# Slots and logit gaps kept in SBUF, and a pair's slots computed in the turn of its choice

## The chip, the cores and the metric

The kernel runs on one core of a Trainium2 chip. The metric is the device time of one execution in microseconds (us); three executions of the kernel before took 1853.95, 1854.62 and 1857.43 us, median 1854.62. The profile was taken from another execution, of 1852.22 us.

The core's engines run programs of their own and meet through semaphores: TensorE (PE; its weight loads are PEld), VectorE (DVE), ScalarE (ACT), GpSimd (POOL) and SyncE (SP), which here only issues DMA transfers. GpSimd issues DMAs too: all that gather or scatter rows by a list of indices.

## The reference, cut to what matters

Four layers follow one another on 8 batches of 512 tokens of 256 numbers: an adapter with a layer norm; a router with eight experts; attention with a feed-forward layer; and a rotation. The change touches what lies between the router and the attention's projections:

```python
# layer 1: h is x normed over features, then over time, then styled per batch
probs = jax.nn.softmax(h_flat @ router_w, axis=-1)
gates, idx = jax.lax.top_k(probs, 2)
gates = gates / gates.sum(-1, keepdims=True)
combine = zeros((N, E)).at[arange(N)[:, None], idx].add(gates)
hid = relu(einsum('nd,edf->nef', h_flat, exp_w1) + exp_b1)
eout = einsum('nef,efd->ned', hid, exp_w2) + exp_b2
x = x + einsum('ned,ne->nd', eout, combine)
# layer 2
x = _ln(src) * (1.0 + scale) + shift
q, k, v = x @ Wq + bq, x @ Wk + bk, x @ Wv + bv
```

Of two logits, the larger one's gate is 1 / (1 + exp(gap)) and the other's exp(gap) times that, where gap is the second logit less the first. This gap and the places of a token's two expert outputs are all that the later stage needs of the routing.

## The kernel before, in words

Five stages follow one another, each a block of the five engines' programs with a barrier behind it: routing (with a setup ahead of it), MoE, qkv, attention, feed-forward with the rotation. The first three are told here; the last two are as they were.

**Routing** (`stage_route`, L443) takes the batches in four pairs i, each with two halves h, which are the batches 2i and 2i+1. A turn of `body(i)` on VectorE ends the work of pair i and begins that of pair i+1: `add_residual` (L910) of the next pair, `time_moments`, the slots of the pair before (`assign(i - 1)`, L962 to L976), `style`, the next pair's first affine, and `choose(i)` (L952 to L960), which finds each token's two best experts (`chosen`). Between choice and slots TensorE counts (`count`, L691): one matmul tells for each token how many ahead of it chose the same expert. `rank` adds up these counts; `slot_i` are the rows of the scratch table `x_slots` at which a token's row goes to its two experts. GpSimd works out the inverse roots of the layer norms (`root`, L852, of levels 0 and 1, and `time_root`, L857) and scatters the styled rows into `x_slots` (`scatter`, L867): 8 tiles of 128 tokens with two experts each, so 16 scatters a pair, 64 in all. A pair's scatters stand in the next pair's turn, as three portions of tiles, 0 to 2, 3 to 4 and 5 to 7, ahead of the two roots of level 1 and behind them. The order of each engine is the order in which its program is written; a reordering takes place nowhere.

The last choice made, the counts of all tokens per expert are known and with them where each expert's rows lie in the MoE's output: `row_i` holds these rows, two a token, and SyncE stores it in the scratch table `slots` (L610). The gaps go to the scratch table `gaps`, a pair at a time (`store_gaps`). SyncE's program ends with the waits for what it stored; L615 is the one for `slots`.

**MoE** (`stage_moe`, L1066) takes 39 tiles of 256 slots, each of one expert, through the two layers, and stores their outputs in `e_rows`.

**qkv** (`stage_qkv`, L1305) takes a batch b a turn, in buffers that alternate by h = b mod 2. SyncE loads the batch's list of rows (`slots`, L1378), its gaps (L1379) and its tokens `x`. GpSimd gathers the two expert rows of each token from `e_rows`, 8 gathers a batch (L1436), for batch b+2 in the turn of batch b: four, then `root(b + 1)` (L1442), then four more, then the lower part of `v` (L1454), and the addition of the bias `bo` to x (L1456, `x3`), for batch b. ScalarE takes the exponential of the gap (L1521); VectorE makes the gates of it (L1563, L1564, L1569) and adds the two expert rows, times their gates, to `x` (`mix`: four operations a row, L1567 and L1571); then follow the batch's moments, the wait for the root, and `normalise` (L1588), behind it the projections on TensorE, and their splitting in an upper and a lower part on ScalarE and VectorE (L1595, L1604).

## Time and profile before

| | before |
|---|---|
| median of three executions | 1854.62 us |
| the profiled execution | 1852.22 us |
| its span, from the first to the last instruction | 1850.5 us |
| PE, DVE, ACT, POOL busy, share of the span | 86%, 78%, 69%, 48% |
| routing with setup, MoE, qkv, attention, feed-forward | 213.8, 496.6, 208.5, 663.1, 268.5 us |

Times in the rows are in microseconds from the span's start; the stretches' columns carry GB/s at the end, and (x...) is a number of instructions. The profile shows what each engine was busy with and, where it had been idle, what ended the idle time. "issue" means that nothing which the profile shows was waited for.

### The profile page before, as it was taken

How to read it: one execution, taken by the hardware profiler on the slowest of the kernel's cores; microseconds unless marked ns; L12 is line 12 of the kernel's file. 1: busy time of each engine (PE TensorE's matmuls, PEld its weight loads, DVE VectorE, ACT ScalarE, POOL GpSimd, SP SyncE). 2: the span in 40 equal slices, each digit the busy share in tenths (PEclk: the TensorE clock that was granted, in tenths of full speed). 3: DMA queues.
4: the chain of work that ended last, by engine and by line, in shares of the span. 5: the costliest groups of instructions: out<-in, count | busy, mean ns of one | idle time of the engine just before them, and what ended most of it. 6: DMA issues, size and time to landing. Idle time of an engine off the chain costs nothing. (4 is left out here: it accounts for less than half of the span.)

```text
span 1850.5 us, 38452 instructions
## 1 busy us (share of the span) xinstructions
PE 1595.5 (86%) x10427; PEld 1296.5 (70%) x10427; DVE 1446.1 (78%) x3335; ACT 1274.2 (69%) x2426; POOL 893.5 (48%) x652
## 2 busy tenths in 40 slices
PE   5754299999999993765399999999999999699998
PEld 3332299999999993655367777777777777478887
DVE  3785588888888883665399999999999999556665
ACT  2586266666666661444299999999999999454553
POOL 2357300000000003555389899988998899323443
PEclk9786699999999996777699999999999999899999
DMA  3545667666766753778699899988898888302210
GB/s 62 210 158 179 236 199 232 222 208 226 231 210 218 231 185 93 241 236 241 185 295 272 262 270 261 271 254 270 257 270 270 261 261 262 79 8 61 68 34 35
DMA packets 290434, 371.37 MB, mean 201 GB/s; under 512 B 66774, under 2 KB 176279, under 8 KB 289879
## 3 DMA queue, kind: packets, MB, share of 16 engines
q1 hardware_dynamic: 283990, 353.95, 63.2%
q0 software_dynamic: 6400, 16.92, 2.7%
q8 instruction: 18, 0.29, 0.1%
q14 instruction: 26, 0.21, 0.0%
HBM read 301.76 MB, written 69.03 MB: 200 GB/s over the span
## 5 line engine op out<-in xcount | busy, mean ns | idle before, releaser
L1892 ACT ACTIVATE att_probs<-att_negated,att_neg_max 128x512 f32<-128x512 f32 x512 | 373.1, 729 | 23.0 <-DVE att_neg_max L1939 23.0
L1948 DVE TENSOR_TENSOR att_pT_lo<-att_pT_bank,att_pT_hi 128x512 fp32r<-128x512 f32 x512 | 351.2, 686 | 0.4 <-ACT att_pT_hi L1900 0.3
L1436 POOL DMA_INDIRECT qkv_e_row<-scratch_e_rows,qkv_slots x64 | 63.7, 995 | 547.1 <-DMA qkv_slots<-scratch_slots 530.4
L1846 PE MATMUL att_pT_bank<-kept_ident,att_probs 128*128 128x128 f32 x2048 | 308.0, 273 | 0.0
L1900 ACT CAST att_pT_hi<-att_pT_bank 128x512 fp32r<-128x512 f32 x512 | 296.0, 578 | 5.8 <-PE att_pT_bank L1846 0.2
L1846 PEld LDWEIGHTS att_pT_bank<-kept_ident,att_probs 128*128 128x128 f32 x2048 | 256.4, 141 | 43.8 <-issue 0.9
L1837 PE MATMUL att_score_bank<-att_qk 128*128 128x512 f32 x512 | 241.8, 473 | 23.1 <-DMA att_qk<-scratch_qk_rows 20.9
L1858 PE MATMUL att_mix_bank<-att_pT_hi,att_v 128*33 128x512 f32 x512 | 222.3, 434 | 1.1 <-ACT att_mixed L1906 1.1
L1858 PE MATMUL att_mix_bank<-att_pT_lo,att_v 128*33 128x512 f32 x512 | 202.0, 395 | 0.0
L1217 PE MATMUL moe_down_bank<-moe_w_hi,moe_hid_hi 128*128 128x256 f32 x624 | 182.4, 292 | 12.9 <-DVE moe_hid_lo L1282 12.8
L1939 DVE CUSTOM_DVE_ANT_0 att_negated<-att_score_bank,attention_ahead_bias 128x512 f32<-128x512 f32 x256 | 175.2, 685 | 6.3 <-PE att_score_bank L1837 1.8
L1203 PE MATMUL moe_up_bank<-moe_xT_hi,moe_w_hi 128*128 128x256 f32 x624 | 177.5, 285 | 2.8 <-DVE moe_xT_lo L1263 2.8
L1939 DVE CUSTOM_DVE_ANT_0 att_negated<-att_score_bank,att_bias 128x512 f32<-128x512 f32 x256 | 175.5, 686 | 5.6 <-POOL att_bias L1784 1.3
L1203 PE MATMUL moe_up_bank<-moe_xT_lo,moe_w_hi 128*128 128x256 f32 x624 | 177.3, 284 | 0.0
L1203 PE MATMUL moe_up_bank<-moe_xT_hi,moe_w_lo 128*128 128x256 f32 x624 | 177.2, 284 | 0.0
L1217 PE MATMUL moe_down_bank<-moe_w_lo,moe_hid_hi 128*128 128x256 f32 x624 | 176.3, 283 | 0.0
L1217 PE MATMUL moe_down_bank<-moe_w_hi,moe_hid_lo 128*128 128x256 f32 x624 | 176.3, 282 | 0.0
L1784 POOL TENSOR_TENSOR attention_ahead_bias<-attention_ahead_bias,attention_ahead_mask 128x2048 f32<-128x2048 f32 x32 | 131.1, 4119 | 18.0 <-POOLq L1372 12.3
L1837 PEld LDWEIGHTS att_score_bank<-att_qk 128*128 128x128 f32 x512 | 96.9, 190 | 54.8 <-DMA att_qk<-scratch_qk_rows 21.1
L1784 POOL TENSOR_TENSOR att_bias<-att_bias,attention_ahead_mask 128x2048 f32<-128x2048 f32 x32 | 131.9, 4122 | 2.8 <-DMA att_bias<-in_fside_Bx16xSxS_dram 2.8
L1217 PEld LDWEIGHTS moe_down_bank<-moe_w_hi,moe_hid_hi 128*128 128x128 f32 x624 | 119.1, 191 | 20.0 <-issue 20.0
L1784 POOL TENSOR_TENSOR attention_ahead_bias<-attention_ahead_bias,att_mask 128x2048 f32<-128x2048 f32 x32 | 131.2, 4123 | 3.7 <-issue 3.3
(352 smaller groups left out, 4136.1 us busy)
## 6 DMA issues: line engine op xcount, KB each, us to landing
attention_ahead_bias<-in_fside_Bx16xSxS_dram SPq DMA_DIRECT2D x64, 1024.0 KB, 6.1
att_bias<-in_fside_Bx16xSxS_dram SPq DMA_DIRECT2D x64, 1024.0 KB, 6.2
moe_w<-in_L_cond_exp_w_dram SPq DMA_DIRECT2D x58, 1024.0 KB, 7.2
att_qk<-scratch_qk_rows SPq DMA_DIRECT2D x384, 64.0 KB, 5.3
moe_ahead_w<-in_L_cond_exp_w_dram SPq DMA_DIRECT2D x20, 1024.0 KB, 5.4
scratch_e_rows<-moe_out SPq DMA_DIRECT2D x39, 256.0 KB, 2.0
scratch_v_rows<-qkv_v_parts SPq DMA_DIRECT2D x8, 1056.0 KB, 9.1
att_v<-scratch_v_rows SPq DMA_DIRECT2D x128, 66.0 KB, 4.9
```

The lines of the kernel that those rows point to most:

```text
L1203: last = eng.matmul(up_bank[f // 2][:, (f % 2) * SLOTS:(f % 2 + 1) * SLOTS], lhsT, rhs, start=(q == 0), stop=(q == len(pairs) - 1))
L1217: last = eng.matmul(down_bank[:, t * D:(t + 1) * D], lhsT, rhs[h][:, f, :], start=(f == 0 and q == 0), stop=(f == FC - 1 and q == 2))
L1436: eng.indirect_dma_start(e_row[h][j][:, t, :], None, k["e_rows"], bass.IndirectOffsetOnAxis(slots[h][:, 2 * t + j:2 * t + j + 1], 0)).then ...
L1784: eng.tensor_tensor(flat, flat, mask[half][:].rearrange("p t s -> p (t s)"), ALU.add).then_inc(bias_masked, 1)
L1837: eng.matmul(bank, qk[j][:, 0, t * P:(t + 1) * P].bitcast(F32R), qk[j][:, 1, :].bitcast(F32R), start=True, stop=True).then_inc(scores_ps, 1)
L1846: last = eng.transpose(pT_bank[s % 4][:, c * P:(c + 1) * P], probs[s % 4][:, c * P:(c + 1) * P], k["ident"][:])
L1858: last = eng.matmul(mix_bank[0:VW, :], v[j][:, c, :].bitcast(F32R), pT[:, c, :], start=(c == 0 and n == 0), stop=(c == TT - 1 and n == 1))
L1892: eng.activation(probs[s % 4][:], negated[s % 4][:], ACT.Exp, bias=neg_max[s % 4][:], scale=-1.0).then_inc(probs_ready, 1)
L1900: eng.copy(pT_hi[j][:, :, t * P:(t + 1) * P], pT_bank[s % 4][:].rearrange("p (c q) -> p c q", q=P)).then_inc(pT_high, 1)
L1939: eng.tensor_tensor_reduce(negated[s % 4][:], score_bank[s % 2][:], bias[j][:, t, :], -1.0, BIG, ALU.add, ALU.min, neg_max[s % 4][:]).then ...
L1948: eng.tensor_tensor(pT_lo[j % 2][:, :, cols], pT_bank[s % 4][:].rearrange("p (c q) -> p c q", q=P), pT_hi[j][:, :, cols].bitcast(F32), ALU ...
```

## The change

`gap` and `row_i` are now tiles in SBUF that live from routing to qkv (`kept_gap`, `kept_row_i`). The tables `gaps` and `slots` in DRAM, the stores into them, the loads from them and their waits are gone. In qkv the gates of all eight batches are made once at the stage's start, and a mix takes its scalar out of the kept gates by the batch's number, which is a register in VectorE's loop. A gather of batch b+2 waits for the mix of batch b (`summed`), which had read the buffer, and for nothing else; GpSimd's loop over the batches is written out.

In routing `assign(i)` stands right behind `choose(i)`, TensorE's `count(i)` goes ahead of `turn_z(i + 1)` of the same turn, and the scatters of the pair before stand in five portions of tiles (0, 1, 2 to 3, 4, 5 to 7).

```diff
@@ routing, SyncE, TensorE @@
-                def store_gaps(i):
-                    eng.wait_ge(slots_ready, i + 1)
-                    eng.dma_start(k["gaps"][ds(i, 1)].rearrange("o p n -> (o p) n"), gap[:]).then_inc(gaps_stored, 16)
...
-                eng.wait_ge(rows_known, 1)
-                eng.dma_start(k["slots"].rearrange("i p n -> p i n"), row_i[:]).then_inc(slots_stored, 16)
...
-                eng.wait_ge(slots_stored, 16)
...
                     if next:
                         up(i + 1, 1)
-                    if before:
-                        count(i - 1)
...
+                    count(i)
                     if next:
                         for h in two:
                             turn_z(i + 1, h, free=(rows_sb, 2 * i + h + 1))
@@ routing, GpSimd @@
                 def body(step, i, next, before=True):
+                    part = iter(zip((0, 1, 2, 4, 5), (1, 2, 4, 5, T2)))
+                    def some():
+                        if before:
+                            scatter(i - 1, range(*part.__next__()))
                     for h in two:
+                        some()
                         if next:
                             root(step, 0, 2 * i + 2 + h, h)
                         time_root(2 * i + h, h)
-                    scattered_by = (0, 3, 5, T2)
-                    for n in range(3):
-                        if before:
-                            scatter(i - 1, range(scattered_by[n], scattered_by[n + 1]))
-                        if next and n < 2:
-                            root(step, 1, 2 * i + 2 + n, n)
+                    for h in two:
+                        some()
+                        if next:
+                            root(step, 1, 2 * i + 2 + h, h)
+                    some()
@@ routing, VectorE @@
-                    eng.wait_ge(gaps_stored, 16 * (i + 1))
-                    eng.tensor_tensor(gap[:], top[:, 1, :], top[:, 0, :], ALU.subtract)
+                    eng.tensor_tensor(k["gap"][:, ds(i, 1), :].rearrange("p o t -> p (o t)"), top[:, 1, :], top[:, 0, :], ALU.subtract)
...
-                    if before:
-                        assign(step, i - 1)
...
                     choose(step, i)
+                    assign(step, i)
@@ qkv, SyncE @@
-                    eng.dma_start(slots[h][:], own(k["slots"], 2 * TT)).then_inc(slots_loaded[h], 16)
-                    eng.dma_start(gap[h][:], own(k["gaps"], TT)).then_inc(x_loaded[h], 16)
...
-                    eng.wait_ge(e_gathered[h], 16 * 2 * TT * (i + 1))
@@ qkv, GpSimd @@
-                    if tiles.start == 0:
-                        eng.wait_ge(slots_loaded[h], 16 * (i + 1))
+                    if tiles.start == 0 and b >= 2:
+                        eng.wait_ge(summed, b - 1)
                     for t in tiles:
                         for j in two:
-                            eng.indirect_dma_start(e_row[h][j][:, t, :], None, k["e_rows"],
-                                                   bass.IndirectOffsetOnAxis(slots[h][:, 2 * t + j:2 * t + j + 1], 0)
+                            at = (b * TT + t) * 2 + j
+                            eng.indirect_dma_start(e_row[b % 2][j][:, t, :], None, k["e_rows"],
+                                                   bass.IndirectOffsetOnAxis(k["row_i"][:, at:at + 1], 0)
@@ qkv, ScalarE, VectorE @@
-                    if after:
-                        gate_odds(b + 2, i + 1, h)
...
-                for h in two:
-                    gate_odds(h, 0, h)
+                eng.activation(odds[:], k["gap"][:].rearrange("p i t -> p (i t)"), ACT.Exp).then_inc(odds_ready, 1)
...
+                    share = lambda j, t: gate[:, j, ds(b * TT + t, 1)]
-                    eng.wait_ge(odds_ready, b + 1)
-                    step(eng.tensor_scalar(gate[h][:, 0, :], odds[h][:], 1.0, None, ALU.add))
-                    step(eng.reciprocal(gate[h][:, 0, :], gate[h][:, 0, :]))
+                    eng.wait_ge(x_loaded[h], 16 * (i + 1))
                     eng.wait_ge(e_gathered[h], 16 * 2 * TT * (i + 1))
                     for t in range(TT):
-                        eng.scalar_tensor_tensor(x[h][:, t, :], e_row[h][0][:, t, :], gate[h][:, 0, t:t + 1], x[h][:, t, :],
+                        last = eng.scalar_tensor_tensor(x[h][:, t, :], e_row[h][0][:, t, :], share(0, t), x[h][:, t, :],
                                                  ALU.mult, ALU.add)
-                    step(eng.tensor_tensor(gate[h][:, 1, :], gate[h][:, 0, :], odds[h][:], ALU.mult))
...
+                eng.wait_ge(odds_ready, 1)
+                step(eng.tensor_scalar(gate[:, 0, :], odds[:], 1.0, None, ALU.add))
+                step(eng.reciprocal(gate[:, 0, :], gate[:, 0, :]))
+                step(eng.tensor_tensor(gate[:, 1, :], gate[:, 0, :], odds[:], ALU.mult))
```

Where the instructions stand, first on GpSimd in routing, in the turn of pair 1 before (the rows of offset and rstd are the roots, `x_slots` the scatters of pair 0):

```order
L857 TENSOR_TENSOR route_rstd<-route_var,kept_half 128x2
L867 DMA scratch_x_slots<-route_h_rows,route_slot_i 39168x256 x6
L852 TENSOR_TENSOR route_rstd<-route_var,kept_half 128x4
L853 TENSOR_TENSOR route_offset<-route_mean,route_rstd 128x4
L867 DMA scratch_x_slots<-route_h_rows,route_slot_i 39168x256 x4
L852 TENSOR_TENSOR route_rstd<-route_var,kept_half 128x4
L853 TENSOR_TENSOR route_offset<-route_mean,route_rstd 128x4
L867 DMA scratch_x_slots<-route_h_rows,route_slot_i 39168x256 x6
```

The same turn of GpSimd after:

```order
L850 DMA scratch_x_slots<-route_h_rows,route_slot_i 39168x256 x2
L835 TENSOR_TENSOR route_rstd<-route_var,kept_half 128x4
L836 TENSOR_TENSOR route_offset<-route_mean,route_rstd 128x4
L840 TENSOR_TENSOR route_rstd<-route_var,kept_half 128x2
L850 DMA scratch_x_slots<-route_h_rows,route_slot_i 39168x256 x2
L835 TENSOR_TENSOR route_rstd<-route_var,kept_half 128x4
L836 TENSOR_TENSOR route_offset<-route_mean,route_rstd 128x4
L840 TENSOR_TENSOR route_rstd<-route_var,kept_half 128x2
L850 DMA scratch_x_slots<-route_h_rows,route_slot_i 39168x256 x4
L835 TENSOR_TENSOR route_rstd<-route_var,kept_half 128x4
L836 TENSOR_TENSOR route_offset<-route_mean,route_rstd 128x4
L850 DMA scratch_x_slots<-route_h_rows,route_slot_i 39168x256 x2
```

The first scatters moved ahead of the roots of level 0 and of the time roots (128x2), and each pair of roots now has a portion ahead of it; the last row's two stand ahead of the last root, and six more follow that root.

VectorE in routing, at the end of a turn before (L910 is the next pair's residual):

```order
L956 TENSOR_TENSOR route_pick<-route_eq,route_key 128x64
L960 TENSOR_TENSOR route_chosen<-route_pick 128x64
L1007 UNCONDITIONAL_BRANCH
L1007 ISA
L910 TENSOR_TENSOR route_x<-route_up_bank,first_x_in 128x512 x2
```

The same end of a turn on VectorE after:

```order
L945 TENSOR_TENSOR route_pick<-route_eq,route_key 128x64
L949 TENSOR_TENSOR route_chosen<-route_pick 128x64
L953 TENSOR_TENSOR kept_gap<-route_top 128x8
L957 TENSOR_TENSOR route_rank<-route_route_bank,route_base 128x64
L958 TENSOR_TENSOR route_base<-route_base,route_route_bank 128x8
L959 TENSOR_TENSOR route_pick<-route_pick,route_rank 128x64
L960 TENSOR_TENSOR route_pick<-route_pick,route_rank 128x64
L962 TENSOR_REDUCE route_slot_f<-route_pick 128x8 x2
```

The slots (`rank` to `slot_f`, and behind it the cast `slot_i`) came between the choice and the next pair's residual.

GpSimd in qkv before, one turn of its loop with its waits:

```order
L1436 DMA qkv_e_row<-scratch_e_rows,qkv_slots 128x256 [waits qkv_slots_loaded1]
L1436 DMA qkv_e_row<-scratch_e_rows,qkv_slots 128x256 x3
L1442 TENSOR_TENSOR qkv_rstd<-qkv_var,kept_half 128x4 [waits qkv_var_ready]
L1436 DMA qkv_e_row<-scratch_e_rows,qkv_slots 128x256 x4
L1454 TENSOR_TENSOR qkv_v_parts<-qkv_v,qkv_v_parts 128x4x16x16 [waits qkv_v_high]
L1456 TENSOR_TENSOR qkv_x<-qkv_x,kept_bo 128x1024 [waits qkv_x3_sb]
```

One turn of GpSimd in qkv after:

```order
L1414 DMA qkv_e_row<-scratch_e_rows,kept_row_i 128x256 [waits qkv_summed]
L1414 DMA qkv_e_row<-scratch_e_rows,kept_row_i 128x256 x3
L1420 TENSOR_TENSOR qkv_rstd<-qkv_var,kept_half 128x4 [waits qkv_var_ready]
L1414 DMA qkv_e_row<-scratch_e_rows,kept_row_i 128x256 x4
L1431 TENSOR_TENSOR qkv_v_parts<-qkv_v,qkv_v_parts 128x4x16x16 [waits qkv_v_high]
L1433 TENSOR_TENSOR qkv_x<-qkv_x,kept_bo 128x1024 [waits qkv_x3_sb]
```

The order stayed; the first gather's wait is another one.

## Rows read from the trace of the kernel before

**Rows 1.** Stretches: length; busy of PE, PEld, DVE, ACT, POOL; clock, DMA share.
```profile
0.00:213.80 213.80, 108.02 (x447) 60.70 (x448) 128.09 (x468) 107.17 (x176) 104.45 (x132) 0.77 0.49 157
...
710.40:918.90 208.50, 110.59 (x512) 93.61 (x512) 105.87 (x261) 80.80 (x129) 109.76 (x88) 0.72 0.71 216
```
**Rows 2.** Timeline of GpSimd in routing: start, duration, line, what, idle before.
```profile
109.79 1.08 POOL L867 DMA_INDIRECT scratch_x_slots<-route_h_rows,route_slot_i  x1 [1.62 <-DVE route_slot_i L976]
...
164.38 1.04 POOL L867 DMA_INDIRECT scratch_x_slots<-route_h_rows,route_slot_i  x1 [0.52 <-issue]
...
184.69 0.96 POOL L867 DMA_INDIRECT scratch_x_slots<-route_h_rows,route_slot_i  x1 [0.30 <-issue]
...
205.58 0.96 POOL L867 DMA_INDIRECT scratch_x_slots<-route_h_rows,route_slot_i  x1 [0.30 <-issue]
```
**Rows 3.** Timeline of VectorE in routing: choice and slots of pairs 0 and 3.
```profile
96.23 0.22 DVE L960 TENSOR_TENSOR route_chosen<-route_pick 128x64 bf16<-128x64 f32 x1
...
108.70 0.17 DVE L976 CAST route_slot_i<-route_slot_f 128x16 f32 x1
...
177.12 0.23 DVE L960 TENSOR_TENSOR route_chosen<-route_pick 128x64 bf16<-128x64 f32 x1
...
179.17 0.17 DVE L976 CAST route_slot_i<-route_slot_f 128x16 int32<-128x16 f32 x1
```
**Rows 4.** Timeline from routing's end to MoE's first instruction of TensorE.
```profile
208.20 0.34 SPq L2313 DMA_DIRECT2D moe_ahead_x<-scratch_x_slots  x1
208.59 0.43 SPq L610 DMA_DIRECT2D scratch_slots<-route_row_i  x1
...
213.80 1.09 PE L1189 MATMUL moe_xT_bank<-kept_ident,moe_ahead_x 128*128 128x128 f32 x4 [35.89 <-PEq L531]
```
**Rows 5.** Waits of SyncE, 195 to 216: total, how many, the longest.
```profile
SPq L615 <- DMA scratch_slots<-route_row_i: 2.1, 1, 2.1
```
**Rows 6.** Waits of the qkv stretch.
```profile
POOL qkv_e_row L1436 <- DMA qkv_slots<-scratch_slots: 530.4, 7, 506.4
...
DVE qkv_x L1567 <- DMA qkv_e_row<-scratch_e_rows,qkv_slots: 27.2, 7, 7.1
...
DVE qkv_z L1588 <- POOL qkv_rstd L1442: 15.0, 6, 4.0
```
**Rows 7.** Timeline of SyncE and GpSimd in qkv.
```profile
710.47 0.35 SPq L1378 DMA_DIRECT2D qkv_slots<-scratch_slots  x1
...
712.97 1.02 POOL L1436 DMA_INDIRECT qkv_e_row<-scratch_e_rows,qkv_slots  x1 [506.43 <-DMA qkv_slots<-scratch_slots]
...
733.13 1.05 POOL L1442 TENSOR_TENSOR qkv_rstd<-qkv_var,kept_half 128x4 f32<-128x4 f32 x1
...
783.68 2.41 POOL L1456 TENSOR_TENSOR qkv_x<-qkv_x,kept_bo 128x1024 f32<-128x1024 f32 x1
...
789.12 1.05 POOL L1436 DMA_INDIRECT qkv_e_row<-scratch_e_rows,qkv_slots  x1 [3.04 <-DMA qkv_slots<-scratch_slots]
...
872.27 2.39 POOL L1456 TENSOR_TENSOR qkv_x<-qkv_x,kept_bo 128x1024 f32<-128x1024 f32 x1
```
**Rows 8.** Timeline of VectorE in qkv: mixes, a gate, starts of normalising.
```profile
741.67 1.67 DVE L1567 SCALAR_TENSOR_TENSOR qkv_x<-qkv_e_row,qkv_gate,qkv_x 128x256 f32<-128x256 f32 x4
...
773.90 1.39 DVE L1588 TENSOR_SCALAR qkv_z<-qkv_x,qkv_mv,qkv_rstd 128x256 f32<-128x256 f32 x4 [3.22 <-POOL qkv_rstd L1442]
...
785.65 1.91 DVE L1567 SCALAR_TENSOR_TENSOR qkv_x<-qkv_e_row,qkv_gate,qkv_x 128x256 f32<-128x256 f32 x4 [4.30 <-DMA qkv_e_row<-scratch_e_rows,qkv_slots]
...
787.48 0.15 DVE L1569 TENSOR_TENSOR qkv_gate<-qkv_gate,qkv_odds 128x4 f32<-128x4 f32 x1
...
862.33 1.57 DVE L1588 TENSOR_SCALAR qkv_z<-qkv_x,qkv_mv,qkv_rstd 128x256 f32<-128x256 f32 x4 [1.96 <-POOL qkv_rstd L1442]
...
873.17 2.96 DVE L1567 SCALAR_TENSOR_TENSOR qkv_x<-qkv_e_row,qkv_gate,qkv_x 128x256 f32<-128x256 f32 x4 [3.22 <-DMA qkv_e_row<-scratch_e_rows,qkv_slots]
...
882.42 1.37 DVE L1588 TENSOR_SCALAR qkv_z<-qkv_x,qkv_mv,qkv_rstd 128x256 f32<-128x256 f32 x4
```

50 lines of the change are left out of this document (16 added, 34 removed).

## The prediction

> **What bounds the kernel now.** The profiled execution took 1852.22 us (span 1850.5 us, the rest lies around it), 2.4 us under the median of the runs, 1854.62 us; the sum below is made against the profiled one and 2.4 us are added at its end. I first cut the span at the blocks' ends [rows 1]. In the page, MoE, attention and feed-forward show TensorE near full; routing and qkv, the two stages that the change touches, do not: in each of them the busiest engine covers little more than half of the stretch (VectorE 128.1 of 213.8 us, TensorE 110.6 of 208.5). The page's chain lies wholly in the last stage, so it can't say what a wait in these two is worth; I read that from each stage's own waits, and then from the timeline of the engine that is late.
>
> Routing ends with GpSimd's scatters. Thirty-two of them stand back to back from 164.38 to the one that starts at 205.58 and ends at 206.54 [rows 2]; one takes 0.96 us and the next follows 0.30 later, 1.265 together. Pair 3's first scatter could have started when its slots were cast, at 179.34 [rows 3], but stood behind pair 2's sixteen until 184.69 [rows 2]. So the queue of scatters, not the choice of the last pair, sets the end. Behind it SyncE issues the first tiles' load, then the `slots` store, waits for that store, and TensorE starts MoE at 213.80 [rows 4, 5].
>
> In qkv the unit is one batch's turn, from the start of its normalising N (VectorE, L1588) to the next. N stands at 773.90 for batch 2 and at 862.33 for batch 6, 22.1 us a turn; the last turn, which gathers nothing, took 20.09 [rows 8]. VectorE waited 15.0 us in six turns for GpSimd's root (rstd), and GpSimd was late because its first half of gathers waited for the landing of the slot list: 530.4 us in seven waits, of which 506.4 are the idle MoE, so 24.0 in six turns [rows 6]. At 789.12 that wait was 3.04 us [rows 7], and the root stood behind this gather and three more.
>
> **Routing, part by part.** *Choice and slots in one turn.* How long slots take behind their choice when nothing stands between is shown by the last pair, which is in the new order already: chosen 177.35, slots 179.34, 2.0 us, with the wait for the count on TensorE inside [rows 3]. For pair 0 that gives 96.45 + 2.0 = 98.4 instead of 108.87. Its first scatter started 0.92 us after the slots, at 109.79 [rows 2, 3]; now 99.4, 10.4 us earlier. What is queued behind VectorE's wait for the count is the next pair's residual; the 2.0 us move from the next body into this one, hidden by nothing on VectorE but also taken from the place where they stood, and the choices end within 3 us of where they did.
>
> *Five portions.* The 64 scatters cost what they cost; 2, 2, 4, 2 and 6 of them now stand ahead of the four pairs of roots and behind the last, where 6, 4 and 6 stood ahead of the later two and behind. Walking GpSimd's queue with 1.265 us a scatter and 0.75 us a time root, pair 2's scatters start when pair 1's end at about 159.1: two, a time root, two, a time root, twelve, so 159.1 + 16 x 1.265 + 1.5 = 180.9 (the later roots have no next pair to serve). Pair 3's slots are there at about 178, so it follows at once with the 21.85 us that it took (184.69 to 206.54): 202.7, **3.8 us** earlier. Bounds: with no idle time at all on GpSimd behind the first scatter about 197.3 (-9); if the insertion on VectorE puts the last choice back by its three times 2 us and the queue runs dry at each, +2. I take -3.8, which is near the case in which the queue is full from the last turn on, as the rows show it.
>
> *The stores that go.* SyncE waited 2.1 us for the landing of the `slots` store, whose issue stood 0.4 us behind the load of the first tiles [rows 4, 5]. Without both the block ends about **2.4 us** earlier; the load of the first tiles, which MoE needs, was issued at 208.20 and has until then landed or is waited for in its place (0 to -2.5; I take -2.4, since MoE's first rows are expert weights' casts). The four gap stores and their wait are worth nothing: no row waits for them long; cover is the routing turn of 30 us.
>
> **qkv, part by part.** *The start.* The first gather was issued at 712.97 after the landing of a list that SyncE issued at 710.47 [rows 7]; now it can go at about 711.0. Sixteen gathers lie ahead of the first root at 733.13 [rows 7], and everything hangs on that: **-1.95 us**.
>
> *The rstd waits.* Of the 15.0 us, 4.0 are the longest, behind the sixteen gathers of the start; the other 11.0 lie in five turns (3.22 at batch 2, 1.96 at batch 6) [rows 6, 8]. They end where GpSimd no longer waits for the list: the gather of two batches ahead now needs only buffers that were read long ago. **-11.0 us.**
>
> *The gate.* Three small operations on VectorE a batch (0.15 us the one at 787.48, [rows 8]) leave the turn: two stand ahead of a wait and are worth nothing, the third stands between the two rows of the mix, so 0.15 and, as an estimate, 0.1 for the step around it, 0.25 in seven turns: **-1.8 us**. Against it stands a register-addressed scalar in eight operations a batch. No row shows its price; bounds are 0 (it is worked out while the operation before still runs, 0.4 us each, 1.67 us for four) and 8 x 0.08 = 0.6 us a turn; I take 0.
>
> *What is late next.* VectorE's wait for the gathered rows, 27.2 us in seven turns [rows 6], looks like more to win, but I give it nothing. At 785.65 the four operations of the mix started while GpSimd's addition of the bias ran until 786.09, and ended at 787.56; at 873.17 they started under one that ran until 874.66, took 2.96 us instead of 1.67, and ended at 876.13 [rows 7, 8]. Both times the end came 1.47 us after GpSimd's. So the mix is held by GpSimd's addition, which ends at N + 12.2 (batch 2) and N + 12.3 (batch 6), and from there to the next N the undisturbed last turn took 7.76 us. A turn without the root's wait is then 12.3 + 7.76 less the 0.25 of the gate, 19.8 us, and five turns come out as the waits did.
>
> The Trainium skill, "SBUF — State Buffer", section "SBUF: two separate sides", says that VectorE and GpSimd share a pair of ports under a lock held for a whole instruction, and that a VectorE operation with two inputs in SBUF stands still as long as a GpSimd instruction on SBUF holds it. The two mixes above agree, with 1.47 us behind GpSimd's end each. By that rule the turn is the 19.8 us of the forecast; without it the mixes would run beside the addition, which is the first rival.
>
> GpSimd itself has room: addition ends N + 12.3, four gathers 5.1, root 1.05, so N + 18.5. The gathered rows must have landed by N + 12.3: at 785.65 they did at N + 11.75, now the second half is issued right behind the root, up to 1.4 us earlier in the turn, while DMA is busier (share 0.71 over the stage [rows 1], 0.76 if the same transfers go in 194 us).
>
> **Sum.** -3.8 - 2.4 - 1.95 - 11.0 - 1.8 = -21.0; 1852.2 - 21.0 = 1831.2 in the profile, 1833 as the median of runs.
>
> **Rivals.** *Mixes run beside GpSimd* (for: 1.67 us when nothing runs there; against: the two ends above): then GpSimd's loop of 18.5 us sets the turn, 1.3 us less in five turns: 1826. Chance 0.10.
> *The gathers become late*: with DMA busier each mix waits some 2 us more for its rows, five turns, -11 in all: 1843. For: the wait of 27.2 us shows that rows are already the last to come; against: they were at N + 11.75 with the list's wait ahead of them. Chance 0.20.
> *Slower: the choice becomes the end of routing.* Choice, count and slots stand in series on VectorE, 2.0 us a turn, and up to 12.6 us of portions now stand ahead of roots that VectorE and ScalarE need for the next pair. If none of it is hidden, three turns grow by 11 us and more, the last choice comes some 33 us later, scatters end 29 us later, and with -2.4 and -14.8 the kernel is at +12: 1866. It decides from a last choice later than about 202, 25 us after 177.35. Against: in the old order six scatters stood in one piece ahead of a root, and the first portion is now two. Chance 0.04.
> *It doesn't do what it says*: the root's wait is replaced by an equal one for gathered rows, and only the barrier and the start remain, about -4: 1850, within 0.2% or just beyond. Chance 0.06.
>
> **How the numbers follow.** The forecast holds 0.60, by itself 1828 to 1838 (routing -9 to +2 on its scatters, register operations up to 0.6 a turn). The range takes in the first rival and most of the second: 1823 to 1846. A measurement of this kernel can tell about 0.2%, 3.7 us, from no change: forecast, first and second rival are faster (0.90), the last is the same (0.06), the third slower (0.04).
>
> **What would show it.** Right: scatters end near 202.7 and the first starts near 99.4; no wait of TensorE's start behind a store; qkv's stretch near 194 us, turns of 19.8, and the wait for rstd nearly gone while the one for gathered rows stays. Wrong: mixes that start at N + 10 and end before GpSimd's addition does (first rival); gathered rows landing behind N + 12.3 (second); a last choice behind 190 with GpSimd idle ahead of pair 3 (third). A changed MoE, attention or feed-forward stretch would speak against the whole account.

## The result

The changed kernel took 1842.34 us (median of four runs, 1841.14 to 1844.49), the kernel before 1854.28 in the same series: a ratio of 0.993, with a 95% interval of 0.9913 to 0.9947. It is faster by 12 us where 21 were forecast; the range of 1823 to 1846 holds it, the forecast's own range of 1828 to 1838 does not. The profiled execution took 1841.14 us, its span is 1839.4. The ratios leave out runs more than 1.5% above the fastest of the same kernel, of which there are four, all of long_rows further down.

The span, cut at the same events in both profiles (N0 and N7 are the starts of normalising of batches 0 and 7 on VectorE, the loads those of SyncE):

| from, to | before | after | difference | forecast |
|---|---|---|---|---|
| start, MoE's first TensorE | 213.80 | 211.90 | -1.90 | -6.2 |
| to qkv's first load | 496.67 | 496.77 | +0.10 | 0 |
| to N0 | 23.74 | 21.77 | -1.97 | -1.95 |
| N0 to N7 | 148.21 | 133.98 | -14.23 | -12.8 |
| N7 to attention's first load | 37.78 | 42.91 | +5.13 | 0 |
| to the end | 930.30 | 932.07 | +1.77 | 0 |
| span | 1850.5 | 1839.4 | -11.1 | -21.0 |

qkv's turns did what was forecast and a little more. What is missing lies behind the last turn, where 5 us came back, and at the end of routing.

### The profile page after: what moved, and what is told of

The parts are those of the page before. It is cut to its first block and busy times, and to the rows that moved or that the text cites. A ratio compares the mean times of both kernels' runs of the same rounds, so it can differ in the third digit from the quotient of the medians.

```text
span 1839.4 us, 38389 instructions
## 1 busy us (share of the span) xinstructions
PE 1595.1 (87%) x10427; PEld 1296.9 (71%) x10427; DVE 1453.4 (79%) x3314; ACT 1272.2 (69%) x2419; POOL 897.0 (49%) x652
## 5 line engine op out<-in xcount | busy, mean ns | idle before, releaser
L1414 POOL DMA_INDIRECT qkv_e_row<-scratch_e_rows,kept_row_i x64 | 62.5, 976 | 522.4 <-POOLq L1108 504.8
## 6 DMA issues: line engine op xcount, KB each, us to landing
scratch_v_rows<-qkv_v_parts SPq DMA_DIRECT2D x8, 1056.0 KB, 13.1
```

Source lines behind the costliest of these rows:

```text
L1414: eng.indirect_dma_start(e_row[b % 2][j][:, t, :], None, k["e_rows"], bass.IndirectOffsetOnAxis(k["row_i"][:, at:at + 1], 0)).then_inc(e_g ...
```

## The profile after

The rows that answer to [rows 2 to 5]: GpSimd's first and last scatter, SyncE's load and TensorE's first instruction of MoE, from the timeline (start, duration, line, what, idle before), and below them what SyncE waited for:

```profile
99.40 1.08 POOL L850 DMA_INDIRECT scratch_x_slots<-route_h_rows,route_slot_i  x1 [8.74 <-DVE route_slot_i L964]
...
203.67 0.96 POOL L850 DMA_INDIRECT scratch_x_slots<-route_h_rows,route_slot_i  x1 [0.30 <-issue]
206.30 0.34 SPq L2288 DMA_DIRECT2D moe_ahead_x<-scratch_x_slots  x1
...
211.90 1.09 PE L1174 MATMUL moe_xT_bank<-kept_ident,moe_ahead_x 128*128 128x128 f32 x4 [34.67 <-PEq L527]
```

```profile
SPq L596 <- DMA scratch_x_slots<-route_h_rows,route_slot_i: 12.9, 1, 12.9
SPq L527 <- PEq L527: 4.9, 1, 4.9
```

The first scatter stands at 99.40, where the prediction put it (99.4). The last one ends at 204.63, and MoE starts 7.27 us behind that. Before, it was 213.80 - 206.54 = 7.26. The wait for the `slots` store is gone from SyncE's list, but a wait of 4.9 us at the block's end stands there now. The same list of the kernel before had, behind the store's 2.1 us [rows 5]:

```profile
SPq L531 <- PEq L531: 2.3, 1, 2.3
```

So SyncE waits at the barrier for someone else about as long as it used to wait with the store inside (2.1 + 2.3 us), and already before, with the store, another engine came to the barrier later than SyncE.

A turn of qkv on VectorE and GpSimd, the answer to [rows 7, 8], from the timeline:

```profile
765.90 1.42 DVE L1559 TENSOR_SCALAR qkv_z<-qkv_x,qkv_mv,qkv_rstd 128x256 f32<-128x256 f32 x4
775.49 3.84 DVE L1538 SCALAR_TENSOR_TENSOR qkv_x<-qkv_e_row,qkv_gate,qkv_x 128x256 f32<-128x256 f32 x4 [2.42 <-DMA qkv_e_row<-scratch_e_rows,kept_row_i]
775.61 2.66 POOL L1433 TENSOR_TENSOR qkv_x<-qkv_x,kept_bo 128x1024 f32<-128x1024 f32 x1
778.40 0.97 POOL L1414 DMA_INDIRECT qkv_e_row<-scratch_e_rows,kept_row_i  x1
779.48 1.67 DVE L1542 SCALAR_TENSOR_TENSOR qkv_x<-qkv_e_row,qkv_gate,qkv_x 128x256 f32<-128x256 f32 x4
785.70 1.42 DVE L1559 TENSOR_SCALAR qkv_z<-qkv_x,qkv_mv,qkv_rstd 128x256 f32<-128x256 f32 x4
```

The gathered rows are there at N + 9.6 (775.49 - 765.90), 2 us earlier in the turn than before, and little is gained by it: the mix's first four operations take 3.84 us and end 1.06 behind GpSimd's addition, which ends at 778.27, N + 12.4. Before, they ended 1.47 behind it; the 0.4 us are about one operation, which now runs ahead of the addition (775.49 and 775.61). GpSimd goes on to the next gather at once, 778.40, with no wait for a list. The turn takes 19.80 us; over five turns (765.90 to 864.42) it is 19.7. Before, the gate stood between the two halves of the mix. Here are the second half in the same turn before, and both halves in the last turn after, which stands outside VectorE's loop, so that the batch's number is a constant there:

```profile
787.66 1.67 DVE L1571 SCALAR_TENSOR_TENSOR qkv_x<-qkv_e_row,qkv_gate,qkv_x 128x256 f32<-128x256 f32 x4
...
854.14 4.05 DVE L1538 SCALAR_TENSOR_TENSOR qkv_x<-qkv_e_row,qkv_gate,qkv_x 128x256 f32<-128x256 f32 x4 [2.12 <-DMA qkv_e_row<-scratch_e_rows,kept_row_i]
858.23 1.67 DVE L1542 SCALAR_TENSOR_TENSOR qkv_x<-qkv_e_row,qkv_gate,qkv_x 128x256 f32<-128x256 f32 x4
```

The second half begins 0.10 us behind the end of the first before (787.56, with the gate at 787.48 under it), 0.15 in the loop after (779.33), and 0.04 outside it (858.19). The waits of the stretch, as in [rows 6]:

```profile
DVE qkv_x L1538 <- DMA qkv_e_row<-scratch_e_rows,kept_row_i: 21.2, 6, 9.9
...
DVE qkv_z L1559 <- POOL qkv_rstd L1420: 3.6, 1, 3.6
```

Of the 15.0 us for the root only the first, 3.6, is left. What is late next was not on the lists that the prediction read: it is SyncE. Its waits for the q and k that it stores, before and after:

```profile
SPq L1392 <- DVE qkv_qk_lo L1604: 33.1, 8, 12.7
...
SPq L1369 <- DVE qkv_qk_lo L1575: 13.0, 1, 13.0
```

Before, it waited for them in every batch, after in the first one only: from there on it is never early. In its timeline the pauses of more than 0.5 us between the first store and the last add up to 44.6 us before and to 1.4 after. Its issues at the stage's end, first before:

```profile
894.46 2.75 SPq L1408 DMA_DIRECT2D scratch_x<-qkv_x  x1
899.03 0.61 SPq L1398 DMA_DIRECT2D scratch_qk_rows<-qkv_qk_hi  x1
...
909.51 4.59 SPq L1408 DMA_DIRECT2D scratch_x<-qkv_x  x1
920.20 0.82 SPq L1711 DMA_DIRECT2D att_qk<-scratch_qk_rows  x2
```

And after:

```profile
879.49 4.61 SPq L1385 DMA_DIRECT2D scratch_x<-qkv_x  x1
884.22 1.16 SPq L1375 DMA_DIRECT2D scratch_qk_rows<-qkv_qk_hi  x1
...
896.25 4.96 SPq L1385 DMA_DIRECT2D scratch_x<-qkv_x  x1
907.33 1.29 SPq L1686 DMA_DIRECT2D att_qk<-scratch_qk_rows  x3
```

Before, SyncE had issued batch 6's last store at 897.21 and stood still until batch 7's q and k were ready at 899.03, N7 + 16.6. After, it is still at batch 6's x3 store until 884.10 and issues batch 7's first store right behind it, at N7 + 19.8. From there its ten stores take 17 us, and attention's first load follows 6.1 us behind the last of them in both kernels (920.20 - 914.10, 907.33 - 901.21). So SyncE runs late by some 3 us at the last batch, and its stores take 2 us longer.

## The experiments

One table first, since most runs are read in it. From each profile: N0 to N7, the tail from N7 to attention's first load, the stream (from the first store of q and k to the end of the last store's issue, L1375 to L1385 of the kernel after), and the stage from qkv's first load to attention's. The last columns are the median and its ratio to the kernel before in the same series, with its interval.

| kernel | N0 to N7 | tail | stream | stage | median | ratio |
|---|---|---|---|---|---|---|
| before | 148.2 | 37.8 | 162.0 | 209.7 | 1854.28 | |
| after | 134.0 | 42.9 | 153.4 | 198.7 | 1842.34 | 0.993 (0.9913 to 0.9947) |
| qkv_part | 134.4 | 44.5 | 154.5 | 200.5 | 1847.19 | 0.9953 (0.9936 to 0.9971) |
| route_part | 149.7 | 41.2 | 166.4 | 214.7 | 1853.51 | 0.9988 (0.9973 to 1.0003) |
| pool_nowait | 133.6 | 48.5 | 157.7 | 203.7 | 1844.79 | 0.9927 (0.9909 to 0.9945) |
| v_on_act | 141.1 | 57.9 | | 220.6 | 1864.34 | 1.0043 (1.003 to 1.0056) |
| bo_on_dve | 125.4 | 51.1 | 152.8 | 198.5 | 1843.04 | 0.9933 (0.9915 to 0.9951) |
| no_x_load | 132.1 | 46.6 | 155.6 | 200.4 | 1842.73 | 0.9921 (0.9895 to 0.9947) |
| long_rows | 142.4 | 40.9 | 157.1 | 205.0 | 1850.97 | 0.9954 (0.9931 to 0.9978) |
| no_x3_store | 134.6 | 36.8 | 144.0 | 193.2 | 1834.16 | 0.9878 (0.986 to 0.9895) |
| no_x3_bo | 124.4 | 45.5 | 142.1 | 191.6 | 1831.58 | 0.9864 (0.9843 to 0.9885) |
| best | 137.1 | 40.8 | 152.3 | 197.2 | 1840.15 | 0.9922 (0.9897 to 0.9948) |
| portions3 | 133.0 | 48.5 | 157.5 | 203.1 | 1848.26 | 0.9947 (0.9926 to 0.9968) |

The executions of one kernel vary by some us, and so do their profiles: the two with qkv as before (before, route_part) have tails of 37.8 and 41.2, four with qkv as after and all its work (after, qkv_part, pool_nowait, portions3) 42.9 to 48.5. Differences below 3 us between two single profiles are therefore not read. The median of the kernel before was 1854.28 to 1855.69 in the four series.

**The two halves alone.** *qkv_part* is the kernel after with the old order of routing, the place of the count among it:

```diff
                         time_moments(step, i, h)
+                    if before:
+                        assign(step, i - 1)
...
                     choose(step, i)
-                    assign(step, i)
...
-                    part = iter(zip((0, 1, 2, 4, 5), (1, 2, 4, 5, T2)))
...
+                    scattered_by = (0, 3, 5, T2)
```

> The change without its routing part: choice and slots in two turns, three portions of scatters, as before; slots and gaps kept in SBUF, no stores and loads of them, qkv as after. Theory (given back at the end): qkv gains as in the changed kernel, 11 us from the first DMA to the first load of attention (198.7 us instead of 209.7): its turns are 19.7 us, and the end behind the last normalising is 5 us longer than before, since SyncE's line of stores is late. Routing: the last scatter ends at 206.5 as before and MoE starts at 213.8 though no store is waited for, since the way from the last scatter to MoE was 7.3 us in both kernels. Profile about 1843 to 1844, median about 1844.5. By the prediction's own reckoning (the store's wait is worth 2.4 us) MoE starts at 211.4 and the median is about 1842.

*route_part* is the kernel before with the new order of routing, and the tables in DRAM:

```diff
-                    if before:
-                        assign(step, i - 1)
...
                     choose(step, i)
+                    assign(step, i)
...
-                    scattered_by = (0, 3, 5, T2)
...
+                    part = iter(zip((0, 1, 2, 4, 5), (1, 2, 4, 5, T2)))
```

> The routing part alone: slots in the turn of the choice, five portions, the count moved; the tables in DRAM with their stores and loads as before, qkv as before. Theory: the last scatter ends at 204.6 as in the changed kernel, MoE starts 7.3 us behind it, near 211.9, with the slots store's wait inside these 7.3 us; qkv takes 209.7 us with a tail of 37 us behind the last normalising. Profile about 1850.3, median about 1852.3 (-2). Rival: the store still counts, since SyncE issues it only behind the last scatter: MoE starts no earlier than SyncE's end of that wait, near 214, and the median is that of before, 1854.3.

Alone, qkv's part is worth 0.47% and routing's 0.12% of the time (8.7 and 2.2 us, the second with an interval that touches 1); both together 0.7%; within their intervals they add up. In both profiles MoE starts 7.27 us behind the last scatter, with the store (211.73 - 204.46) and without (217.93 - 210.66): the store's wait was worth nothing, and the prediction's 2.4 us with it. qkv_part's last scatter ended later than the 206.5 expected, at 210.66, in the same order of routing as before: such is the spread between profiles.

**Who holds routing's end.** *pool_nowait*:

```diff
                 scatter(PAIRS - 1, range(0, T2))
-                for done in scattered:
-                    eng.wait_ge(done, 16 * 2 * T2)
```

> The changed kernel, but GpSimd does not wait at the end of routing for its scatters to land (SyncE waits for all of them, and still does). Theory 1: the 7.3 us from the last scatter to MoE are GpSimd's, which begins its way to the barrier only when it has seen the scatters land, some 1.7 us behind the last issue; then MoE starts 1 to 2 us earlier than 211.9, and the median is about 1841. Theory 2: GpSimd's way to the barrier takes its time from the last scatter on, whatever it waits for itself, or another engine holds the barrier: MoE starts at 211.9 and the median is that of the changed kernel, 1842.3.

GpSimd's last scatter and MoE's start in this kernel:

```profile
207.14 0.96 POOL L850 DMA_INDIRECT scratch_x_slots<-route_h_rows,route_slot_i  x1 [0.30 <-issue]
...
213.67 1.09 PE L1172 MATMUL moe_xT_bank<-kept_ident,moe_ahead_x 128*128 128x128 f32 x4 [33.00 <-PEq L527]
```

5.57 us instead of 7.27, as theory 1 had it: GpSimd comes last to the barrier, and its own wait for the landing was 1.7 us of its way there. That scatters ended later in this execution hides the 1.7 us in this profile, and the medians don't tell them either (0.9927 beside 0.993; 1844.79 us where theory 1 expected about 1841). Two more kernels with this edit, best and all3, have 5.56 and 5.57. What GpSimd does in the remaining 5.6 us, no row shows; at the ends of MoE and of qkv, where it has issued nothing for long, SyncE waits 0.2 us at the barrier.

**Whether SyncE's line holds its stores.** *v_on_act*:

```diff
@@ SyncE @@
-                    eng.wait_ge(v_split, b + 1)
-                    eng.sem_inc(passed_sp, 1)
-                    eng.dma_start(k["v_rows"][ds(b * H, H)].rearrange("h p n -> p h n"),
...
@@ ScalarE, behind its copy of x3 @@
+                    eng.wait_ge(v_split, b + 1)
+                    eng.sem_inc(passed_act, 1)
+                    eng.dma_start(k["v_rows"][ds(b * H, H)].rearrange("h p n -> p h n"),
...
```

> The changed kernel, but the store of v in qkv (1 MB a batch) is issued by ScalarE on a queue of its own, behind its last work for the batch; SyncE keeps the stores of q, k and x3. Theory 1 (SyncE's line): the x3 store's issue takes 5 to 8 us because it stands behind the v store in one queue; with v elsewhere it takes under 3, SyncE is no longer late at the last batch, and the stage's end behind the last normalising goes from 43 us back to 37 or less: median about 1837. Theory 2 (DMA throughput): the DMA engines are the limit, whatever queue feeds them; the tail stays at 43 us and the median at 1842 or above. Theory 3 (the tail grew for another reason than the stores, a cost of the stage's change by itself): the x3 store gets shorter, but the tail stays. A cost to look for: ScalarE held at its issue, which would lengthen turns beyond 19.7.

The x3 store's issue fell to 1 to 3 us, as theory 1 said, and everything else went the other way: 9 us slower than before, 22 slower than the changed kernel. The DMA view's rows on the v store (KB each, median us from issue to landing), after and here:

```profile
scratch_v_rows<-qkv_v_parts SPq DMA_DIRECT2D x8, 1056.0 KB, 13.1
```

```profile
q10 hardware_dynamic: 16512, 8.65, 2.0%
...
scratch_v_rows<-qkv_v_parts ACTq DMA_DIRECT2D x8, 1056.0 KB, 22.4
...
qkv_x<-scratch_y SPq DMA_DIRECT2D x8, 512.0 KB, 12.3
```

The v store lands after 22.4 us instead of 13.1, the loads of x after 12.3 (9.2 after the change), and VectorE now waits for those too:

```profile
DVE qkv_x L1538 <- DMA qkv_x<-scratch_y: 21.4, 3, 7.3
```

Theory 1 fell: a line of its own for v makes the x3 store's issue short, but not the stage. The run changes one thing more: ScalarE waits for GpSimd's part of v ahead of the issue, which held it 4.6 us in two turns, so the loss is not that of the second queue alone. The Trainium skill, "DMA: Bandwidth & Descriptors", section "Issuing engines are not separate DMA queues", says that DMAs issued by several engines run on the same 16 DMA engines and save only time of issuing. The trace agrees as far as no gain goes; the loss of 22 us is this run's.

**Whether GpSimd's addition holds the mix, and whether turns set the stage's end.** *bo_on_dve*:

```diff
@@ GpSimd @@
-                    eng.tensor_tensor(x3[h][:], x3[h][:], k["bo"][:].unsqueeze(1).to_broadcast([P, TT, D]), ALU.add
-                                      ).then_inc(x3_ready, 1)
@@ ScalarE @@
-                        last = eng.copy(x3[h][:, j * TT // 2:(j + 1) * TT // 2, :].rearrange("p t d -> p (t d)"), row_bank[j][:])
@@ VectorE, behind split_x(b + 1, 1 - h) @@
+                        last = eng.tensor_tensor(x3[h][:, rows, :], row_bank[j][:].rearrange("p (t d) -> p t d", d=D),
+                                                 k["bo"][:].unsqueeze(1).to_broadcast([P, TT // 2, D]), ALU.add)
```

> The changed kernel, but the bias bo is added by VectorE while it reads x3 from PSUM (two operations behind its split of the next x, in a stretch in which it waits), in place of ScalarE's copy and GpSimd's 2.4 us addition. On the turn: if GpSimd's addition holds the mix (theory 1), the first four operations of the mix take 1.7 us instead of 3.8 and the turn falls from 19.7 to 17.5 to 18 us; if the mix is late for another reason and the addition only stands beside it (theory 2), the turn stays at 19.7 or grows by the 1.3 us of the two operations. On the stage: if DMA sets qkv's end (theory A), the stage still takes about 200 us from its first DMA to attention's first load, the tail behind the last normalising grows from 43 to 53 us or so, and the median stays 12 us under before; if the stage's end follows the turns (theory B), it is some 12 us shorter still, 24 under before.

A turn of it on VectorE and, in the second fence, the stretch behind N7 (length, busy time of PE, PEld, DVE, ACT and POOL, clock, DMA share, GB/s):

```profile
785.06 1.42 DVE L1551 TENSOR_SCALAR qkv_z<-qkv_x,qkv_mv,qkv_rstd 128x256 f32<-128x256 f32 x4
...
792.17 1.28 DVE L1584 TENSOR_TENSOR qkv_x<-qkv_row_bank,kept_bo 128x512 f32<-128x512 f32 x2
794.38 1.93 DVE L1530 SCALAR_TENSOR_TENSOR qkv_x<-qkv_e_row,qkv_gate,qkv_x 128x256 f32<-128x256 f32 x4 [0.93 <-DMA qkv_e_row<-scratch_e_rows,kept_row_i]
...
802.67 1.42 DVE L1551 TENSOR_SCALAR qkv_z<-qkv_x,qkv_mv,qkv_rstd 128x256 f32<-128x256 f32 x4
```

```profile
858.55:909.66 51.11, 14.23 (x72) 11.74 (x72) 11.40 (x20) 9.91 (x14) 5.17 (x3) 0.62 0.68 202
```

The mix starts at N + 9.3 as after the change, and without the addition takes 1.93 us instead of 3.84; this turn is 17.61 us. It was GpSimd's addition that held the mix. And the shorter turns are worth nothing: N0 to N7 is 8.6 us shorter, the tail 8.2 longer, the stage 198.5 us as after the change, the median 12 us under before. Behind N7 the DMA engines' mean busy share is 0.68.

**What the stream of stores hangs on.** *no_x_load* leaves the loads of x out for batches 2 to 7:

```diff
                     eng.wait_ge(z_ready, b + 1)
-                    load(i + 1, h)
```

> The changed kernel without the loads of the tokens x in qkv for batches 2 to 7 (the mix then adds to what stands in the buffer): 0.5 MB less of some 5 MB that DMA moves in a turn, and one DMA less of SyncE's eleven; nothing else is changed. Theory A (DMA, whichever queue feeds it, is what SyncE's line waits for): SyncE is less late at the last batch, its first store of q and k at most 18 us behind the last normalising instead of 20 to 24, and the tail is about 39 us instead of 43 to 48; median 15 to 17 us under before. Rival (the tail is a fixed cost of the changed stage): tail 43 or more, median 12 under before.

Theory A missed and its rival came: tail 46.6, stream 155.6, median as after the change (six runs of 1831.95 to 1847.16). Some ten per cent less to move does not help, when it is loads. *long_rows*:

```diff
-            ("x_slots", [N_ROWS, D], F32), ("y0", [B, S, D], F32),
+            ("x_slots", [N_ROWS, D], F32), ("y0", [B, P, TT * D], F32),
...
-            ("v_rows", [B * H, P, TT * VW], F32), ("x3", [B, S, D], F32),
+            ("v_rows", [B * H // GROUP, P, GROUP * TT * VW], F32), ("x3", [B, P, TT * D], F32),
```

> The changed kernel with another layout of three tables in DRAM: v in rows of four heads (2112 bytes a partition instead of 528), x3 and y0 with a partition's four tokens side by side (4096 bytes instead of 1024). Bytes, issues and order stay. Theory A (DMA's throughput with these short rows limits the stores): the x3 store's issue falls from 5 to 8 us to 3 or less, SyncE's line is no longer late, tail 38 us or less, median 15 to 18 under before. Rival 1 (bytes alone count, not their rows): nothing moves, 12 under before. Rival 2 (long rows spread worse over the engines): slower than the changed kernel.

The x3 store's issue fell to 0.9 to 3.1 us, and SyncE was less late (N7 + 17.8), but turns grew to 20 to 23 us from the third on, since VectorE waited 38.5 us for gathered rows instead of 21.2:

```profile
DVE qkv_x L1538 <- DMA qkv_e_row<-scratch_e_rows,kept_row_i: 38.5, 6, 9.9
```

The stage is 205.0 us. The runs spread from 1830.83 to 1863.72; the ratio, 0.9954, has an interval that overlaps the changed kernel's, so by its time this kernel is not shown to differ from the changed one. In this profile the wait moved from SyncE's stores to the gathers. *all3*, this with bo_on_dve and pool_nowait in one, was to show whether the gains add up:

> Three of these in one: bo added by VectorE, the long rows, and GpSimd not waiting for its scatters at routing's end. If DMA sets qkv's end and long rows make it faster, the gains add up: 1.7 from the barrier, 5 from the long rows and part of the 12 that shorter turns allow: 18 to 28 us under before. If long rows are worth nothing: 13 to 14 under before, with turns of 17.5 and a tail of over 50.

They don't: 1856.39 us, ratio 1.001 (0.9992 to 1.0028), slower than the changed kernel, with turns of 17 to 18 us up to the third and of 22 to 24 in the next three. MoE started 5.57 us behind the last scatter there too.

*no_x3_store* takes the disputed stream itself and makes it shorter:

```diff
-                    eng.dma_start(k["x3"][ds(b, 1)].rearrange("o (t p) d -> p (o t) d", p=P), x3[h][:]
-                                  ).then_inc(x3_stored[h], 16)
+                    if not third and b == B - 3:
+                        eng.dma_start(k["x3"][0:1].rearrange("o (t p) d -> p (o t) d", p=P), x3[h][:]
+                                      ).then_inc(x3_stored[h], 16)
+                    else:
+                        eng.sem_inc(x3_stored[h], 16)
```

> The changed kernel with one x3 store instead of eight in qkv (and the last stage reads that one for every batch): of each batch's 3.6 MB of stores 0.5 MB are left out; loads, gathers and all computing stay. In the kernels so far with the new qkv, from the first store of q and k to the end of the last store's issue took 153 to 156 us, whatever the turns took. Theory A (the stream of stores is the floor of the stage): the stream gets shorter by up to its share, 14%, until the turns set the end again: attention's first load 30 to 33 us behind the last normalising instead of 43 to 48, the stage near 188 to 190 us, median 20 to 24 under before. Rival (the tail belongs to the changed stage and not to its stores): tail 40 or more, median 12 to 14 under before.

SyncE's waits for q and k in this kernel, and its issues at the end:

```profile
SPq L1369 <- DVE qkv_qk_lo L1578: 55.3, 8, 13.0
...
875.60 0.60 SPq L1381 DMA_DIRECT2D scratch_v_rows<-qkv_v_parts  x1
882.29 0.60 SPq L1375 DMA_DIRECT2D scratch_qk_rows<-qkv_qk_hi  x1
...
891.34 1.21 SPq L1381 DMA_DIRECT2D scratch_v_rows<-qkv_v_parts  x1
902.73 1.29 SPq L1689 DMA_DIRECT2D att_qk<-scratch_qk_rows  x3
```

SyncE waits in every batch again, and stands still from 876.2 to 882.29, until batch 7's q and k are ready, at N7 + 16.4; the tail is 36.8 us with turns of 19.9, and the median is 21.5 us under before, as theory A had it. Its tail of 30 to 33 and stage of 188 to 190 were too short by 4. Of the 6.1 us that the tail lost, 3.4 are SyncE's lateness (N7 + 19.8 after the change); the rest is 6.7 us less of issuing behind N7, most of it the last batch's own x3 store, of which 4.1 come back, since attention's first load now follows 10.2 us behind the last issue instead of 6.1. *no_x3_bo* adds bo_on_dve's edit to it:

> As the run before it (one x3 store instead of eight), and bo added by VectorE, which makes turns of 17 to 19 us. With all stores in place this edit of VectorE's left the stage at 198.5 us. Theory A: with the stream of stores shortened, the shorter turns now reach the stage's end, at least in part: stage 180 to 185 us, median 25 to 30 under before. Rival: the stage's end stays where the run before it has it, since the turns are still not what sets it: 20 to 24 under before.

Turns shorter by 10 us in sum brought the stage from 193.2 to 191.6 and the median from 21.5 to 24.1 under before, less than theory A's 25 to 30; the two ratios' intervals overlap, so the measured gain is nearer to the rival's than to theory A's. SyncE has pauses up to 820.5 and none behind it: the shortened stream, 142.1 us beside 144.0, holds the end once more, but only its later part runs without a stop.

**Two more.** *portions3* asks what five portions are worth:

```diff
-                    part = iter(zip((0, 1, 2, 4, 5), (1, 2, 4, 5, T2)))
...
+                    scattered_by = (0, 3, 5, T2)
+                    for n in range(3):
+                        if before:
+                            scatter(i - 1, range(scattered_by[n], scattered_by[n + 1]))
+                        if next and n < 2:
+                            root(step, 1, 2 * i + 2 + n, n)
```

> The changed kernel with the scatters in three portions as before (6, 4 and 6, ahead of the roots of level 1 and behind them); slots in the turn of their choice and all else as changed. Theory (the queue of scatters sets routing's end, and the early slots fill it): the first scatter comes some 5 us later than at 99.4, since both level-0 roots and time roots stand ahead of it; later portions stand in one piece ahead of roots, so choices come later; the last scatter ends 1 to 4 us later than 204.6, median 0 to 4 us above the changed kernel's. Rival (the five portions cost more than they give, as each stands ahead of a root): the last scatter ends at 203 or earlier.

```profile
110.24 1.08 POOL L850 DMA_INDIRECT scratch_x_slots<-route_h_rows,route_slot_i  x1 [0.18 <-issue]
...
206.84 0.96 POOL L850 DMA_INDIRECT scratch_x_slots<-route_h_rows,route_slot_i  x1 [0.30 <-issue]
```

With early slots and three portions the first scatter starts at 110.24, near where it started in the old order [rows 2] and not some 5 us behind 99.4, as expected: the roots of level 0 and the two time roots stand ahead of it. So an early first scatter takes both, the early slots and the early place in the queue. What the five portions are worth is not shown: the last scatter ends at 207.80, inside the spread of the other profiles with the new order, and the ratio's interval overlaps the changed kernel's. The choices did not come later, as I had expected of three portions (the last at 177.35 + 0.2, after the change 176.45 + 0.2). *best* tried to bring the first store forward, with pool_nowait's edit in it:

```diff
-                for h in two:
-                    gather(h, range(TT))
-                root(0)
+                gather(0, range(TT))
+                gather(1, range(0, TT // 2))
+                root(0)
+                gather(1, range(TT // 2, TT))
```

> The changed kernel with two edits: GpSimd doesn't wait for its scatters at routing's end, and in qkv's beginning the first root stands behind 12 of the 16 first gathers instead of all 16. If the stream of stores is the floor and runs from its first store on, what brings the first store forward is worth its whole time: VectorE's first wait for the root, 3.6 us, falls to about 1, so the stage is 2.5 us shorter, and routing's end 1.7: median 15 to 17 under before. If the second batch's rows then come too late, the second turn gives it back: 13 to 14 under.

```profile
723.18 1.39 DVE L1558 TENSOR_SCALAR qkv_z<-qkv_x,qkv_mv,qkv_rstd 128x256 f32<-128x256 f32 x4 [1.17 <-POOL qkv_rstd L1418]
734.07 1.67 DVE L1537 SCALAR_TENSOR_TENSOR qkv_x<-qkv_e_row,qkv_gate,qkv_x 128x256 f32<-128x256 f32 x4 [3.84 <-DMA qkv_e_row<-scratch_e_rows,kept_row_i]
```

The first wait for the root fell from 3.6 to 1.17 us and N0 came 2.4 us earlier in the stage (19.33 behind its first load), but the second batch's rows were 3.84 us late, and the second N stands where it stood (38.26 behind the first load, 38.77 after the change). 1840.15 us, ratio 0.9922: the intervals of this and the changed kernel overlap, so no version is shown to beat it.

## Why the prediction was right or wrong

- **The turns of qkv: size right, one term wrong, made up for by luck.** 19.8 us were forecast and 19.7 measured; the root's wait went except for the first, the start gave 1.97 us of 1.95, and from N0 to N7 it came out 1.4 us better than the sum. But the gate's 0.25 us a turn was not there to win between the halves of the mix: it ran under the first half's end, and the second half began 0.10 us behind that before and begins 0.15 behind it in the loop now. Where the batch's number is a constant it is 0.04, so a scalar taken by the batch's number in a register costs 0.11 us a turn, which the prediction took as 0; the 0.08 us an operation of its upper bound no run shows. What made up for both is one operation of the mix that gets ahead of GpSimd's addition, 0.4 us a turn, which the sum did not have.
- **What is late next in the turn: right.** GpSimd's addition sets it; rows that landed 2 us earlier gained 0.4 (3.84 us for the mix's first half), and bo_on_dve took the addition away and got turns of 17 to 19. The first rival, mixes beside GpSimd, is refuted by the same rows. The rule of the Trainium skill that the prediction weighed ("SBUF — State Buffer", "SBUF: two separate sides") agrees with both.
- **The step that failed: qkv's end was taken as fixed behind N7.** The sum moved the last batch's stores along with its N, and of DMA it asked only whether the gathered rows would come in time. They did. The stores didn't: 64 stores of q and k, 8 of v and 8 of x3 stand in SyncE's queue back to back and need 152.3 to 157.7 us from the first to the last, in every kernel that has all of them in that queue in their old rows and turns of 17 to 20 us. Before, 22-us turns were slower than that (162.0) and SyncE had pauses. So the gain of 16 us in start and turns was given back by 5.1 at the end. Shown by two runs in opposite directions: turns cut by 8.6 us (bo_on_dve) leave the stage as it is; stores cut by nearly 14% (no_x3_store) give SyncE its pauses back, shorten the stage by 5.5 us and put the median 8 us below the changed kernel's.
- **The barrier: failed.** The 2.4 us for the `slots` store were taken from SyncE's wait as if SyncE came last to the barrier. GpSimd did (without its own wait MoE started 1.7 us sooner behind the last scatter, pool_nowait), and MoE began 7.27 us behind its last scatter with the store or without. The trace before had the sign: behind the store's landing SyncE still waited 2.3 us at the barrier. A wait that ends a stage's queue is worth its time only if no other engine comes to the barrier later, and the prediction did not look at who does.
- **The scatters: mechanism right, size off in this profile.** First scatter and order came as walked, pair 2's scatters ended 1.0 us later than the 180.9 of the sum, since each turn on GpSimd had small waits, and four of the last sixteen were slow; so 1.9 us instead of 3.8. Over the profiles with the new order the end is 201.1 to 208.1, over the two with the old one 206.5 and 210.7, so the size is known to some 3 us; route_part's ratio gives 2.2 us for routing as a whole.
- **The range held by its second rival's time, not by its reason.** 1843 stood there for gathers that come late by 2 us a turn; the gathered rows came at N + 9.6 in the turn shown, and what came late was SyncE's stores, once. That the range holds the result is luck.
- **Open:** the 1.8 us that attention and feed-forward took longer in the profile after. In the other profiles this rest is 929.1 to 932.3 us, in either group, so nothing hangs on it. And what sets the rate of the stream of stores: not the loads beside it (no_x_load), not their line (v_on_act); the rows' length moves the wait from SyncE to the gathers (long_rows). That fewer x3 stores help is shown; what is full is not: over the stream the DMA engines' mean share is 0.75 before and 0.77 after.

## What to carry to other kernels

When a turn gets shorter, look at every queue that had pauses before, stores included, and not only at those that someone waited for. Its issue times are no fixed price: without its pauses SyncE's stream took 117 us before and 152 after, for the same transfers, so a sum of the old issue times would have called them harmless. What such a queue lacks didn't show in the turns here, as no engine waited for a store until the block's end, but it was paid there in one piece. At a barrier look for the engine that comes last; a wait of another one was free here.

## What the runs showed of the hardware

- Where a block ends with GpSimd's scatters, the next block's first instruction came 7.26 to 7.29 us behind the last scatter's end (11 profiles), 5.56 or 5.57 where GpSimd doesn't wait for their landing (3 profiles). At the end of blocks in which GpSimd had long issued nothing, SyncE waited 0.2 us at the barrier.
- With 1 MB stores issued by ScalarE on a second queue, and ScalarE's wait ahead of them, the whole stage was slower: landing 22.4 us instead of 13.1, 22 us on the kernel.
- SyncE's issue of the same store is not of one length: 0.60 us for 256 KB of q and k behind a pause, 1.1 to 1.7 in a row in the last batch; for the x3 store behind the v store 2.8 to 4.6 us before, with pauses, and 4.6 to 8.5 after.
- Four operations of VectorE's mix take 1.67 us alone and 3.84 beside GpSimd's addition; a group whose scalars are taken by a number in a register begins 0.15 us behind the group before it, 0.04 where the number is a constant.
